# A graph layer, its feature steps and its scatter target: batches interleaved, all message chunks multiplied on ScalarE, results added into the output itself

## The edit

Four edits:

1. **The order on TensorE** from step 8 on. `sums` takes a list of halves. Tile t-3 is summed in step t (one step earlier than before), its first half ahead of the first batch's `aggregate`, its second half behind it; `q_T(t - 2)` follows, then the second batch, and then `project(t + 1)`, ahead of the step that reads it. Step 8 itself still sums tile 4 and projects tile 8 as before.
2. **The order on VectorE and ScalarE.** On VectorE the first batch of a step goes between the two halves of `pairs`, the second behind `heads`. On ScalarE the first batch goes ahead of `norms`, the second behind it, and `windows` ahead of `squares`.
3. **Who multiplies.** For batches below `early` ScalarE multiplies all four chunks (16 instructions) and VectorE none; `s_msg` is then given by the one-hot. From batch 50 on all is as before.
4. **The output.** `sum_d` and its zeroing go. `res` is stored to `out` in five DMAs and one for the 53 rows of the last tile; GpSimd adds the results straight into `out`, with a bounds check that drops slots which hold no node; the copy and SP's wait for the additions go. Waits for the stores count one DMA more.

The core of the diff (passing lists of batches instead of step numbers, which changes nothing by itself, is left out in most places):

```diff
@@ SP
-            sp.dma_start(sum_d[NP:NP + P, :], zrow).then_inc(s_zero, 16)
...
-                sp.dma_start(sum_d[c * LW * P:(c + 1) * LW * P, :].rearrange("(t p) c -> p t c", p=P),
-                             res[:, c * LW:(c + 1) * LW, :]).then_inc(s_res, 16)
+                a, b = c * LW, min((c + 1) * LW, NT - 1)
+                sp.dma_start(ot[:, a:b, :], res[:, a:b, :]).then_inc(s_res, 16)
+                if c == LC - 1:
+                    sp.dma_start(out[(NT - 1) * P:N, :], res[0:TAIL, NT - 1, :]).then_inc(s_res, 16)
...
-            sp.wait_ge(s_fy, 16 * NJ)
-            sp.dma_start(out.rearrange("n c -> (n c)").rearrange("(p w) -> p w", p=P),
-                         sum_d[0:N, :].rearrange("n c -> (n c)").rearrange("(p w) -> p w", p=P)).then_inc(s_res, 16)
@@ GpSimd
-                pool.indirect_dma_start(sum_d, bass.IndirectOffsetOnAxis(pidx[:, j:j + 1], 0),
-                                        ys[j % 2], None, compute_op=ALU.add).then_inc(s_fy, 16)
+                pool.indirect_dma_start(out, bass.IndirectOffsetOnAxis(pidx[:, j:j + 1], 0),
+                                        ys[j % 2], None, bounds_check=N - 1, oob_is_err=False,
+                                        compute_op=ALU.add).then_inc(s_fy, 16)
...
-            pool.wait_ge(s_res, 16 * LC)
+            pool.wait_ge(s_res, 16 * (LC + 1))
@@ ScalarE
-                for k in range(KA, SB * TE):
+                for k in range(0 if b < early else KA, SB * TE):
...
+                edge_columns(edges(step)[0:1])
                 if 0 <= t - 1 < NT:
                     norms(t - 1)
-                if step > S_BULK:
-                    edge_columns(step)
+                edge_columns(edges(step)[1:])
+                if T_KP <= t - 2 < NT:
+                    windows(t - 2)
                 if t < NT:
                     squares(t)
-                if T_KP <= t - 2 < NT:
-                    windows(t - 2)
@@ TensorE
-            def sums(t):
+            def sums(t, groups=range(KD)):
...
-                for g in range(KD):
+                for g in groups:
...
-                if t >= 4:
+                if 4 <= t <= S_EDGE:
                     sums(t - 4)
...
-                if t < NT:
+                if t <= S_EDGE:
                     project(t)
-                edge_sums(step)
+                if S_EDGE <= t < NT + 3:
+                    sums(t - 3, (0,))
+                edge_sums(edges(step)[0:1])
+                if S_EDGE <= t < NT + 3:
+                    sums(t - 3, (1,))
...
                     q_T(t - 2)
+                edge_sums(edges(step)[1:])
+                if S_EDGE <= t < NT - 1:
+                    project(t + 1)
@@ VectorE
-                    V.tensor_tensor(oh[b % OB], under(iota_f[:, :], SB * TE), over(tdl[:, m:m + SB * TE], P), ALU.is_equal)
+                    ins = V.tensor_tensor(oh[b % OB], under(iota_f[:, :], SB * TE), over(tdl[:, m:m + SB * TE], P), ALU.is_equal)
+                    if b < early:
+                        ins.then_inc(s_msg, 1)
...
-                    dve.wait_ge(s_gg[u], 16 * SB * TE * (b // NBUF + 1))
-                    v = gb[u][:, 0:KA, 0:D].rearrange("p k (h c) -> p k h c", c=GD)
-                    V.tensor_tensor(v, v, over(wm[:, m:m + KA, 0:GH], GD), ALU.mult).then_inc(s_msg, 1)
+                    if b >= early:
+                        dve.wait_ge(s_gg[u], 16 * SB * TE * (b // NBUF + 1))
+                        v = gb[u][:, 0:KA, 0:D].rearrange("p k (h c) -> p k h c", c=GD)
+                        V.tensor_tensor(v, v, over(wm[:, m:m + KA, 0:GH], GD), ALU.mult).then_inc(s_msg, 1)
...
+                edge_batches(edges(step)[0:1])
                 if 0 <= t - 3 < NT:
                     pairs(t - 3, 1)
...
-                edge_batches(step)
+                edge_batches(edges(step)[1:])
```

More of the change, by code:

```diff
@@ L164, in gps_layer @@
         xn_d = dram("xn_d", [NP + P, D])
-        sum_d = dram("sum_d", [NP + P, D])
         AW = 32000
@@ L876, in _ @@
                 ins.then_inc(s_own, 1)
-            pool.wait_ge(s_zero, 32)
+            pool.wait_ge(s_zero, 16)
             pool.wait_ge(s_xst, 16 * LC)
@@ L971, in scaled_messages, with edge_columns @@
                 ins.then_inc(s_wc, 1)
-            def edge_columns(step):
-                for b in edges(step):
+            def edge_columns(batches):
+                for b in batches:
                     weight_columns(b)
@@ L1074, in _ @@
             for step in range(S_T, S_A):
-                edge_columns(step)
+                edge_columns(edges(step))
             def squares_of_sums(n):
@@ L1269, in aggregate, with edge_sums @@
                     last.then_inc(s_agg, 1)
-            def edge_sums(step):
-                for b in edges(step):
+            def edge_sums(batches):
+                for b in batches:
                     if b:
@@ L1391, in _ @@
                         slot_words(p)
-            edge_sums(S_T)
+            edge_sums(edges(S_T))
             pe.wait_ge(s_kvc, 1)
@@ L1402, in _ @@
             last.then_inc(s_cft, 1)
-            edge_sums(S_T + 1)
+            edge_sums(edges(S_T + 1))
             pe.wait_ge(s_kvc, 2)
@@ L1409, in _ @@
             last.then_inc(s_cft, 1)
-            edge_sums(S_T + 2)
+            edge_sums(edges(S_T + 2))
             pe.wait_ge(s_kvc, 3)
             pe.wait_ge(s_wpt, 16)
-            edge_sums(S_T + 3)
+            edge_sums(edges(S_T + 3))
             def mix_out(m):
@@ L1838, in accumulate, with edge_batches @@
                 V.tensor_tensor(q, q, ps[:, 6 + s, 0:ACOL], ALU.add).then_inc(s_accd, 1)
-            def edge_batches(step):
-                for b in edges(step):
+            def edge_batches(batches):
+                for b in batches:
                     u = b % NBUF
@@ L1992, in _ @@
             ins.then_inc(s_kvc, 1)
-            edge_batches(S_T)
+            edge_batches(edges(S_T))
             dve.wait_ge(s_cft, 1)
@@ L2003, in _ @@
             ins.then_inc(s_kvc, 1)
-            edge_batches(S_T + 2)
-            edge_batches(S_T + 3)
+            edge_batches(edges(S_T + 2))
+            edge_batches(edges(S_T + 3))
             def gram_terms(r):
```

12 lines of the change are left out of this document (6 added, 6 removed).

## The computation

```python
edge_index = jnp.stack([src, dst])
xn = _layernorm(x, axis=-1)
x = x + gnn(xn, edge_index, W, att_src, att_dst, bias) + mix(xn, Wqkv, bqkv, Wproj, bproj, temperature)
x = x + ffn(_layernorm(x, axis=-1), Wg, bg, W1, b1, W2, b2)
```

## Where the time went without the edit

| | |
|---|---|
| median of 3 runs | 1449.74 us |
| lowest, highest run | 1444.14, 1452.1 us |
| the profiled execution's own time | 1443.35 us |
| its span in the trace | 1441.3 us |
| TensorE busy | 1202.2 us (83%) |
| VectorE, GpSimd, ScalarE busy | 847.1, 669.3, 609.0 us |
| granted clock of TensorE, mean | 0.91 of full speed |

### Its profile

The page is one execution under the profiler, slowest core; times in us unless marked ns, Lnnn a source line. Parts: engine busy times, 40 slices in busy tenths (PEclk is TensorE's granted clock), DMA queues, the critical chain, the costliest instruction groups (busy, mean ns, idle before and its releaser), DMA issues.

```text
span 1441.3 us, 25299 instructions
## 1 busy us (share of the span) xinstructions
PE 1202.2 (83%) x7992; PEld 865.4 (60%) x7993; DVE 847.1 (59%) x1771; ACT 609.0 (42%) x1967; POOL 669.3 (46%) x626
## 2 busy tenths in 40 slices
PE   3789956748778877899999999275999999999994
PEld 2645533425444544545455556174899999999994
DVE  8599859788888887644545446878222233332221
ACT  1400011444554446587777777250333333333331
POOL 2070000675556556777777777630333333333331
PEclk9999966779988988999999999657999999999997
DMA  5635374432222223333434333773122222222223
GB/s 178 213 121 198 140 283 140 141 94 74 79 83 82 78 80 92 99 114 100 117 114 117 103 115 113 289 277 131 31 36 37 37 36 36 36 36 36 36 36 103
DMA packets 67570, 153.67 MB, mean 107 GB/s; under 512 B 12962, under 2 KB 41559, under 8 KB 66263
## 3 DMA queue, kind: packets, MB, share of 16 engines
q0 software_dynamic: 32640, 75.27, 21.0%
q1 hardware_dynamic: 33478, 74.93, 14.7%
q10 hardware_dynamic: 1360, 2.33, 0.5%
HBM read 131.76 MB, written 23.92 MB: 108 GB/s over the span
## 4 chain that ended last, share of the span: by engine, by line
PE 66%; DVE 20%; issue 4%; DMA 3%; POOL 2%; ACT 1%; DVEq 1%; SPq 0%; POOLq 0%; ACTq 0%
PE ps L1267 15%; PE ps L1560 14%; PE ps L1570 13%; DVE arena L1829 4%; PE ps L1463 4%; PE ps L1208 4%; PE ps L1475 3%; PE ps L1296 2%; PE ps L1217 1%; PE ps L1421 1%; DVEq L1833 1%; PE ps L1175 1%; POOL arena L853 1%; DVE arena L1786 1%; DMA h_d<-arena 1%
## 5 line engine op out<-in xcount | busy, mean ns | idle before, releaser
L853 POOL DMA_INDIRECT arena<-h_d,tables x440 | 449.1, 1021 | 189.5 <-issue 126.1
L1267 PE MATMUL ps<-arena 128*128 128x264 f32 x880 | 246.1, 434 | 86.2 <-DVE acc L1838 63.6
L1267 PEld LDWEIGHTS ps<-arena 128*128 128x128 f32 x880 | 181.2, 214 | 143.9 <-issue 91.4
L970 ACT ACTIVATE arena<-arena 128x64 f32<-128x64 f32 x880 | 222.0, 339 | 17.6 <-DMA arena<-h_d,tables 17.6
L1560 PE MATMUL ps<-acc 128*128 128x128 f32 x1792 | 211.3, 277 | 0.0
L895 POOL DMA_INDIRECT sum_d<-acc,tables x56 | 89.8, 1603 | 254.9 <-DVE acc L2217 247.4
L1560 PEld LDWEIGHTS ps<-acc 128*128 128x128 f32 x1792 | 206.5, 193 | 0.3
L1570 PE MATMUL ps<-arena,acc 128*128 x896 | 202.5, 379 | 0.0
L1137 ACT ACTIVATE acc<-ps,b_s 128x128 f32<-128x128 f32 x448 | 128.1, 369 | 120.1 <-PE ps L1560 120.1
L1570 PEld LDWEIGHTS ps<-arena,acc 128*128 128x128 f32 x896 | 166.0, 190 | 20.3
L2205 DVE COPY acc<-arena 128x1024 f32 x112 | 78.3, 700 | 123.8 <-PE ps L1560 123.3
(11 more groups left out here) (368 smaller groups left out, 1489.6 us busy)
## 6 DMA issues: line engine op xcount, KB each, us to landing
arena<-dl_d SPq DMA_DIRECT2D x22, 640.0 KB, 6.9
arena<-lo_d SPq DMA_DIRECT2D x16, 784.0 KB, 4.4
arena<-h_d,tables POOLq DMA_INDIRECT x440
arena<-in_w SPq DMA_DIRECT2D x4, 1664.0 KB, 11.7
arena<-in_w SPq DMA_DIRECT2D x4, 1632.0 KB, 25.5
arena<-hi_d SPq DMA_DIRECT2D x16, 343.0 KB, 5.1
h_d<-arena SPq DMA_DIRECT2D x25, 128.0 KB, 1.7
sum_d<-res SPq DMA_DIRECT2D x5, 640.0 KB, 7.9
```

Of the source, the lines that this page charges most:

```text
L853: pool.indirect_dma_start(gb[u][:, k, 0:D], None, h_d, bass.IndirectOffsetOnAxis(tsrc[:, j:j + 1], 0)).then_inc(s_gg[u], 16)
L970: ins = A_.activation(v, v, ACT.Copy, scale=wm[:, m + k, h:h + 1])
L1267: last = MM(ps[:, 6 + s, 0:ACOL], oh[b % OB][:, m, :], gb[u][:, m, :], start=(k == 0), stop=(k == TE - 1))
```

## Timing with the edit

The edit saved 4.0% of the run time.

| | before | changed |
|---|---|---|
| median of 4 runs | 1448.01 us | 1390.6 us |
| lowest, highest | 1444.14, 1452.1 us | 1387.87, 1392.12 us |
| ratio, with its 95% interval | | 0.9597 [0.9578, 0.9615] |
| profiled execution, span | 1443.35, 1441.3 us | 1390.92, 1389.2 us |
| ScalarE, VectorE busy | 609.0, 847.1 us | 697.0, 815.9 us |

The changed kernel is faster by 4.0%. The forecast was 1386 us, the range 1372 to 1408: the time came out 4.6 us above the forecast, inside the range. The profiled sum was 1382.4, the profiled execution took 1390.9, 8.5 us more. Two terms of the sum make up nearly all of that, the output (5.5 us) and the steps (2.3 us); the experiments separate them.

The account below looks back on a forecast made before the run. It took TensorE and VectorE taking turns in steps 8 to 24 as the bound, ScalarE afterwards. Savings 45.1 + 3 + 0 + 12.9 = 61.0 us off 1443.35 gave 1382.4; plus 3.6, a median of 1386 us, range 1372 to 1408.

Parts of the forecast that it names:

- one term, 45.1 us: Steps 8 to 24: new order and moved multiplies together bring 222.8 us down to 177.7, at 10.45 us a step.
- The clock: Steps 8 to 24: with short waits TensorE's work runs at full clock, 9.14 us a step; granted clock near 1.00.
- The rival of a lasting low clock: Steps 8 to 24: clock stays at 0.87 or lower, 11.7 us a step, 21 us more, 1407 in all; chance 0.13.
- ScalarE is the fullest that has no lead: Steps 8 to 24: ScalarE's 10.2 us of work a step sets the step; GpSimd's 10.5 us has a lead.
- for handovers: Steps 8 to 24: a quarter of a microsecond a step added to ScalarE's 10.2 us, giving 10.45 us.
- part 1: Steps 8 to 24: the new order ends the turn-taking of TensorE and VectorE; a step lasts as long as the fullest engine's work.
- the 3.6 us that were added: Whole kernel: added to the profiled sum of 1382.4 us to give the median forecast, 1386 us.
- Part 3: Steps 25 to 32: ScalarE decides, 65.5 us against 68.75, 3 us less.
- Part 4: Mix stage: up to 2 us more at its start, the 2.11 us wait at its end should go; counted as 0.
- Part 5: Output at the kernel's end: nothing runs beside the copy, so removing it takes 12.9 us off; checked additions cost 0.
- the span ending within 1 us of the last addition's landing: End of the kernel: a sign named ahead that would show the prediction right.
- parts 1 and 2: Steps 8 to 24: new order, and multiplies moved from VectorE to ScalarE at 0.24 us each; together 45.1 us less.

Follow-up runs that it names:

- experiment 2: Changed kernel with the moved multiplies given back to VectorE, so new order and new output only; 1405.58 us, ratio 0.972 to the kernel before.
- experiment 3: Kernel before with only the multiplies moved to ScalarE (batches 0 to 49), old order and output; 1447.55 us, ratio 1.0019 to the kernel before.
- experiment 6: Changed kernel with the register load of a step's first accumulate issued ahead of the first half of `pairs`; 1380.17 us, ratio 0.9553 to the kernel before.
- experiment 1: Kernel before with only the new output (additions straight into `out`, bounds check, no copy); 1439.05 us against 1445.82, ratio 0.9955.
- experiment 4: Changed kernel with the wait for the last additions moved from GpSimd to SP; 1386.23 us, ratio 0.9586 to the kernel before.
- experiments 7 and 11: Quarter of the gathers left out from batch 8: 7, of the changed kernel, 1388.64 us; 11, of experiment 9 with VectorE multiplying again from step 25, 1372.49 us.
- experiment 9: Changed kernel with both the early register load and SP instead of GpSimd waiting for the last additions; 1377.47 us, ratio 0.9521 to the kernel before.

## Looking back

### Why the prediction was right, and which of its steps were not

**The loop between the two engines** was the right thing to read. The order alone takes 24.7 us off steps 8 to 24 and 9.6 off steps 25 to 32; with the output that makes 40 us (experiment 2, 1445.82 to 1405.58). The multiplies alone bring nothing (experiment 3), on top of the order some 15 us. The prediction counted both as one term, 45.1 us, and 42.8 were measured.

**The clock** rose as taken: message sums at the time that the earlier trace rows showed behind the shorter wait (3.97 us for sixteen against 3.90 there), granted clock 0.97 in steps 8 to 24. It rose in experiment 2 too (0.98) and not in experiment 3 (0.86), so it goes with TensorE's long waits, which the order takes away, and not with who multiplies. The rival of a lasting low clock is out.

**Which engine bounds** was wrong, with a result that nearly hid it. "ScalarE is the fullest that has no lead" at 10.2 us. In the changed kernel VectorE bounds, with its 9.89 us of work, start to start, and 0.65 us of a register load, 10.54 us. The prediction's quarter of a microsecond "for handovers" had the size of nothing in the trace: no handover holds VectorE. What was missed: part 1 moved the first accumulate from behind `heads` to behind L1809, and I costed the instructions that moved, not the register load that comes with one and the cover that it lost. A step of 10.59 us in the mean against 10.45 makes 2.3 us over the seventeen; against what the same order gives with the load covered, it is 8.9 us over these steps and 9.6 in the whole kernel (experiment 6).

**Luck.** That the forecast for the steps came so near is in part chance. With the load covered the seventeen steps last 171.15 us (experiment 6), 6.5 us less than the forecast of 177.7: ScalarE's work was 9.98 us a step (169.65 / 17) and not 10.2, and no handover added a quarter. The missed load put 8.9 us back. And the 3.6 us that were added because the profiled execution of before lay below the median of its runs were not there: the changed kernel's profiled execution lay 0.3 us above its median. So of the 8.5 us by which the sum was short only 4.6 show in the median.

**ScalarE's 0.24 us** a multiply held in a row of sixteen (3.83 us), in all steps. The budget of the Trainium skill (ScalarE: Activation LUTs, Rules for kernel authors) of about 0.3 us and 0.83 ns an element, which by estimate made a step of 13.8 us of ScalarE, does not hold for such a row: experiment 6 runs 32 multiplies and all else in 10.07 us. Its rule to multiply on VectorE is right for the old order (experiment 3, nothing won) and does not hold for the new one (some 15 us).

**Part 3**: forecast 65.5, measured 65.95.

**Part 4**: 0 against -1.5. TensorE's wait for ScalarE there fell from 5.7 us in all, the longest 2.11, to 3.6, the longest 1.2; the text named it and then did not count it.

**Part 5** was mis-sized, 12.9 against 7.4 us: the step that failed is "nothing runs beside it". What ran beside the copy was GpSimd's `DRAIN` of 6.27 us, and without the copy it lies in the open. The end of the span was 12.9 us behind the last addition's landing, and is 6.7 us behind it now: 6.2 us less. The rest of the 7.4, some 1.1 us, is the last addition itself, which landed 3.8 us behind its start before and 2.7 in the changed kernel and in experiments 1 and 4; the prediction's bound for dropped slots was 0.5 us, and that they are the cause is not shown. The line "the span ending within 1 us of the last addition's landing" failed with it; it ends 6.7 us behind. I could have seen this in the trace of before, which has the `DRAIN` as a row, from 1428.5 us on. The Trainium skill (Runtime: NRT & Kernel Launch, The ~15µs preamble/postamble breakdown) lists a barrier, a reset of semaphores and another barrier with the reset of DMA rings behind every kernel, 1.5, 1.5 and 2 us, 5 us as an estimate. The size is near the 6.7 us here, but the trace does not agree on what they hold: 6.27 us are the one `DRAIN`, and the exchange of semaphores behind it takes 0.2 us.

So the spans, which were to fall by 61.0 us, fell by 52.1, and the 8.9 us between are accounted for to 0.1: 5.5 for the copy, 2.3 for parts 1 and 2, 0.2 for part 3, 2.4 in two stretches where nothing was forecast (1.4 ahead of step 8, which begins anywhere from 302.6 to 309.2 us in the traces here, and 1.0 behind the mix stage, unexplained), less 1.5 in the mix stage.

**Of the other signs** named ahead, ScalarE's busy share (169.65 of 180.01 us, 94%), its spacing and GpSimd's waits (5.3 us) came as said. The checked additions cost nothing that shows: 1549 ns at least and 1586 in the median, in both kernels.

### What to carry to other kernels

Where no engine is full, look for two engines that take turns before looking at who is busiest: work taken off an engine in such a loop is only waited for (experiment 3), and pays once an order has broken the loop (experiment 2 and the changed kernel). When instructions are moved, follow what they covered: a register load (look for the last semaphore wait ahead of it), a program's end or a transfer has a price that the old trace's waits do not show, because something lay over it (the sequencers' rows behind the last work show the end). After each bound that goes, ask for the next by taking a part of it away (experiments 7 and 11), since a resource that has lost its lead looks in the waits as if it bound.

### What was not expected of the hardware

- A register load takes 303 + 190 + 23 ns on VectorE's sequencer, 0.52 us. (The Trainium skill, DMA: Bandwidth & Descriptors, Latency and other measured facts, gives about 600 ns as the floor of such a load; the rows are a little below it, the open gap of 0.65 us a little above.) That sequencer runs up to 3 us ahead of its engine, and hides the load, except right behind an instruction that waited at a semaphore: there it left 0.65 us open. That it is the semaphore wait which holds the sequencer, and not the shortness of that instruction alone, is read from the starts of the loads and was not tried by itself.
- GpSimd's sequencer ends its program with a `DRAIN` of 6.27 us (before, changed kernel, experiment 1), where SP's takes 7 ns. It begins behind GpSimd's last wait; in experiment 4, where no wait stands there, it begins at once and ends 6.27 us behind GpSimd's last DMA instruction (8.05 us in all). The span ends 0.2 us later unless something else, as the copy before, lasts longer. What it does in this time is open.
- The 440 gathers have a mean of 1007 to 1035 ns in kernels that issue the same gathers (1021 before, 1031 and 1035 in two runs of the changed kernel, 1011 in experiment 6, 1007 in experiment 3). The median is 946 ns in these; why the long ones are more in some runs stays open. In the profiled run of experiment 9, 7 us over its others, they were waited for; the mean was 1023 ns, the median 949.
